# Routing the first four blocks of a graph-attention and mixture-of-experts layer one by one, and moving ScalarE's copy of a tile's result ahead of a silu

## The edit

`GROUPS` becomes (0), (1), (2), (3), (4, 5) ... (12, 13), (14), (15): blocks 2 and 3 were one group and are two, which makes eleven groups of ten. By the formulas for `STEP_OF` and `ROUTE_OF`, block 2's second norm moves from step 5 to step 4 and block 3's from 6 to 5; their routing moves from step 7, together, to steps 5 and 6, and their scatters from steps 8 and 9 to 6 and 7. The groups from (4, 5) on stay in their steps. In the second stage, ScalarE's `result(i - 1)` stands ahead of the silu of tile i's third chunk, not behind it.

```diff
-GROUPS = [(0,), (1,)] + [(b, b + 1) for b in range(2, NB - 2, 2)] + [(NB - 2,), (NB - 1,)]
+GROUPS = [(b,) for b in range(4)] + [(b, b + 1) for b in range(4, NB - 2, 2)] + [(NB - 2,), (NB - 1,)]
...
             for i in range(TILES):
                 for c, (p0, m) in enumerate(CHUNKS):
                     j = i * NC + c
+                    if c == 2 and i >= 1:
+                        result(i - 1)
                     sc.wait_ge(h1_done, j + 1)
                     wait(sc, hid_set, j - 1)
                     SCA.activation(act[j % 2][0:m, :], h1_ps[j % 2][0:m, :], ACT.Silu).then_inc(act_set, 1)
-                    if c == 2 and i >= 1:
-                        result(i - 1)
                     if j >= 1:
                         coarse(j - 1)
```

## What the kernel has to compute

```python
def gnn(inp, adj, W1, W2, W3):
    h1, h2, h3 = inp @ W1, inp @ W2, inp @ W3
    e = leaky_relu(einsum('bnd,bmd->bnm', h1, h2), 0.2)
    e = where(adj[None] > 0, e, -1e12)
    return relu(softmax(e, axis=-1) @ h3)

def ffn(x, router_w, w1, w2, w3):
    probs = softmax(x @ router_w.T)
    topk_probs, topk_idx = top_k(probs, 2)
    topk_probs = topk_probs / (sum(topk_probs, -1, keepdims=True) + 1e-09)
    gates = einsum('nk,nke->ne', topk_probs, one_hot(topk_idx, 8))
    h = silu(einsum('nc,ehc->neh', x, w1)) * einsum('nc,ehc->neh', x, w3)
    return einsum('ne,nec->nc', gates, einsum('neh,ech->nec', h, w2))

x = x + gnn(layernorm(x), adj, W1, W2, W3)
x = x + ffn(layernorm(x), router_w, w1, w2, w3)
```

## The kernel as it stood

| | before |
|---|---|
| median of 3 runs (lowest to highest) | 634.53 us (633.29 to 636.43) |
| the profiled execution, its span | 634.13 us, 632.4 us |
| busy PE, DVE, ACT, POOL | 447.7, 415.6, 313.2, 393.1 us |
| scatters to `sorted_rows` (POOL, L804) | 128 of 1011 ns mean, from 55.8 to 271.4 us |
| adds to `out_dram` (POOL, L829) | 156 of 1590 ns mean, first at 300.9 us |
| share of POOL in the chain that ended last | 35% (L829 27%, L804 7%) |
| VectorE's busy time in 60 to 200 us | 109.9 of 140 us |
| POOL's and TensorE's busy time in 300 to 500 us | 154.2 and 181.1 of 200 us |

### Its profile

The page is one execution under the profiler, slowest core; times in us unless marked ns, Lnnn a source line. Parts: engine busy times, 40 slices in busy tenths (PEclk is TensorE's granted clock), DMA queues, the critical chain, the costliest instruction groups (busy, mean ns, idle before and its releaser), DMA issues.

```text
span 632.4 us, 8200 instructions
## 1 busy us (share of the span) xinstructions
PE 447.7 (71%) x2123; PEld 341.2 (54%) x2123; DVE 415.6 (66%) x1243; ACT 313.2 (50%) x653; POOL 393.1 (62%) x315
## 2 busy tenths in 40 slices
PE   4577577767776330039988999999899998987920
PEld 3465466655655320027656667667677666765610
DVE  4899959788776778006757767767677676774720
ACT  3467576785677320015445555545555554553510
POOL 4313701756755577710777878788788784878765
PEclk9877877787778555559999999999999999998975
DMA  7604563552211123363587979789798797868532
GB/s 205 189 7 142 197 212 111 191 208 62 85 55 60 51 67 131 110 237 137 151 210 182 206 187 205 183 217 208 183 219 198 206 206 198 199 123 222 104 25 25
DMA packets 59598, 96.62 MB, mean 153 GB/s; under 512 B 7072, under 2 KB 44320, under 8 KB 53536
## 3 DMA queue, kind: packets, MB, share of 16 engines
q1 hardware_dynamic: 32992, 77.34, 37.2%
q0 software_dynamic: 26560, 18.76, 20.7%
HBM read 61.75 MB, written 34.33 MB: 152 GB/s over the span
## 4 chain that ended last, share of the span: by engine, by line
POOL 35%; issue 18%; DVE 15%; PE 13%; DMA 9%; ACT 8%; SPq 2%; POOLq 0%; ACTq 0%; DVEq 0%
POOL out_dram L829 27%; POOL sorted_rows L804 7%; DMA out_dram<-y_row,xt 6%; ACT rows L403 2%; PE ps L270 2%; PE ps L271 2%; PE ps L272 2%; PE ps L311 2%; DVE stats L535 2%; PE ps L314 1%; ACT att L458 1%; ACT xn L416 1%; PE ps L299 1%; DVE stats L553 1%; DVE row_sum L666 1%
## 5 line engine op out<-in xcount | busy, mean ns | idle before, releaser
L829 POOL DMA_INDIRECT out_dram<-y_row,xt x156 | 248.1, 1590 | 109.0 <-issue 45.7
L804 POOL DMA_INDIRECT sorted_rows<-rows,where x128 | 129.5, 1011 | 99.0 <-DVEq L629 61.8
L496 ACT ACTIVATE act<-ps 128x512 f32<-128x512 f32 (+1 forms) x117 | 69.8, 596 | 155.9 <-PE ps L272 155.9
L742 DVE TENSOR_TENSOR hid<-ps,act 128x512 f32<-128x512 f32 (+1 forms) x117 | 80.7, 690 | 99.7 <-PE ps L272 99.7
L270 PE MATMUL ps<-x_hi,w 128*128 128x512 f32 (+1 forms) x234 | 100.3, 429 | 1.9 <-DMA w<-split_w 1.9
L271 PE MATMUL ps<-x_lo,w 128*128 128x512 f32 (+1 forms) x234 | 93.4, 399 | 0.0
L272 PE MATMUL ps<-x_hi,w 128*128 128x512 f32 (+1 forms) x234 | 93.3, 399 | 0.0
L724 DVE TENSOR_TENSOR hid_lo<-hid,hid_hi 128x512 fp32r<-128x512 f32 (+1 forms) x117 | 80.3, 687 | 9.2 <-ACT hid_hi L483 9.2
L483 ACT ACTIVATE hid_hi<-hid 128x512 fp32r<-128x512 f32 (+1 forms) x117 | 72.7, 622 | 0.0
L270 PE MATMUL ps<-hid_hi,w 128*128 128x512 f32 (+1 forms) x117 | 49.3, 422 | 21.4 <-ACT y_sb L488 21.4
L346 PE MATMUL ps<-ident,xt 128*128 128x128 f32 x156 | 25.3, 287 | 44.6 <-DMA xt<-sorted_rows 44.6
(11 more groups left out here) (142 smaller groups left out, 756.2 us busy)
## 6 DMA issues: line engine op xcount, KB each, us to landing
w<-split_w SPq DMA_DIRECT2D x39, 1066.0 KB, 5.7
xt<-sorted_rows SPq DMA_DIRECT2D x39, 260.0 KB, 2.9
split_w<-w SPq DMA_DIRECT2D x8, 1066.0 KB, 4.9
w_raw<-weights_dram SPq DMA_DIRECT2D x8, 533.0 KB, 6.2
x_in<-x_dram SPq DMA_DIRECT2D x16, 256.0 KB, 5.4
out_dram<-x_in SPq DMA_DIRECT2D x16, 256.0 KB, 4.4
out_dram<-y_row,xt POOLq DMA_INDIRECT x156
sorted_rows<-fill SPq DMA_DIRECT2D x9, 260.0 KB, 4.2
```

The costliest lines, as they stand in the source:

```text
L496: SCA.activation(act[j % 2][0:m, :], h1_ps[j % 2][0:m, :], ACT.Silu).then_inc(act_set, 1)
L742: DVE.tensor_tensor(hid[j % 3][0:m, :], h3_ps[j % 2][0:m, :], act[j % 2][0:m, :], ALU.mult).then_inc(hid_set, 1)
L804: POOL.indirect_dma_start(out=sorted_rows, out_offset=bass.IndirectOffsetOnAxis(ap=where[k][r % SR][:, c:c + 1], axis=0), in_=rows[k][:, b ...
L829: POOL.indirect_dma_start(out=out, out_offset=bass.IndirectOffsetOnAxis(ap=xt[i % XR][:, g, C:C + 1].bitcast(i32), axis=0), in_=y_row[i % ...
```

## Timing with the edit

Change in run time: +0.84%.

The changed kernel takes 640.02 us (639.21 to 640.79), the kernel before 634.53 us, each over five runs; the ratio is 1.0084, with a 95% interval of 1.0068 to 1.01. It is 0.8% slower. The profiled execution took 639.21 us, its span is 637.5 us, 5.1 us more than before.

What follows compares the result with a forecast made beforehand. VectorE's step chain was taken to bound the first stage and GpSimd's adds the second: 634.5 + 6.3 (first stage) - 1.5 (copy) = 639.3 us, range 634.5 to 642.5.

Steps and rivals of the forecast that it cites:

- one more group to route on VectorE: First stage: VectorE's step chain bounds without a gap; steps 4 and 5 become like step 3, 6.3 us more.
- 6.3 us on the first stage: First stage, steps 3 to 9: two single-block steps (31.1 us) replace a light step and a pair's routing step (24.8 us).
- GpSimd's hole, filled by earlier scatters, buys nothing: First stage: blocks 2 and 3 scattered earlier, into GpSimd's 29.0 us hole, gain nothing.
- the copy is worth little: Second stage: GpSimd sets the end, so TensorE's gain becomes longer waits for rows; about 1.5 us gained.
- the 1.5 us forecast: Second stage: total gain from the moved copy, first result some 0.5 us earlier plus 1.2 us of later waits.
- The 20.2 us: Second stage: TensorE's wait for the copy over 36 tiles, which the change moves forward.
- an earlier first result: Second stage: the first result comes some 0.5 us earlier.
- GpSimd's waits for later ones: Second stage: GpSimd's waits for `y_row` after the first tile, 1.2 us of 30.8 us, counted as gained.
- The rival: Second stage: TensorE holds adds more; a third of 20.2 us gained, first-stage loss hidden in light steps, 628 us; faster 0.09.

## Afterwards

### Why the prediction was right, and which of its terms were off

**The main cause of the loss, as forecast: one more group to route on VectorE, in a stretch where VectorE has no slack.** With the four blocks routed alone and the copy left where it was, the kernel took 641.35 us against 635.17 (ratio 1.01, interval 1.007 to 1.013), so the loss of 0.8% lies there. Routing a group is a chain of some fifty small VectorE operations (1293 instructions on VectorE after, 1243 before), most of which wait for the one ahead of them, and it costs nearly the same for one block (four columns in most operations) as for two (eight). Rows of the kernel before, from VectorE's timeline, show it: two operations of a Newton step, for a single block and then for a pair.

```profile
47.67 0.16 DVE L568 TENSOR_TENSOR newton<-newton,var_eps 128x4 f32<-128x4 f32 x1
47.86 0.16 DVE L569 SCALAR_TENSOR_TENSOR rstd<-newton,rstd 128x4 f32<-128x4 f32 x1
...
97.69 0.17 DVE L568 TENSOR_TENSOR newton<-newton,var_eps 128x8 f32<-128x8 f32 x1
97.89 0.17 DVE L569 SCALAR_TENSOR_TENSOR rstd<-newton,rstd 128x8 f32<-128x8 f32 x1
```

An operation takes 0.16 us, one on twice the data 0.17 us, and from start to start it is 0.19 and 0.20 us. The Trainium skill, VectorE: DVE Perf Modes, in its section on the TRN2 errata, says that VectorE operations which read SBUF pay a fixed extra latency per instruction, and gives a measured fixed term of about 150 cycles at 0.96 GHz, which is, as an estimate, 0.156 us. The 0.16 and 0.17 us of these rows agree with that page. By the starts in VectorE's timeline of the kernel before, all that belongs to a group (second norm, routing, places) takes 9.6 us for single blocks (0 and 1, in step 3, one pass of the first stage's loop) and 10.9 us for pairs (in step 7). Two single blocks instead of a pair thus add an estimated 8.3 us (2 x 9.6 - 10.9) to VectorE, and 7.5 us reach the end of the stage: the scatters of blocks 10 and 11 begin at 217.03 us, not at 209.52. With three of four Newton steps taken out of the two lone groups (3.5 us of VectorE), they began at 213.73 us, VectorE still waited for no other engine in these steps, and the time was 637.69 us, a ratio of 1.0038 where the changed kernel has 1.0084.

**The forecast put 6.3 us on the first stage; it was 7.5.** The sum was built by moving the pattern of steps by two and putting two steps like step 3 (31.1 us) for a light step and one with a pair's routing (24.8 us). Steps 4 and 5 took 15.7 and 15.9 us, 0.5 us more than twice the 15.6 us of step 3. The next four steps, which repeat the pattern of four steps before, took 0.4 us more than those, and steps 10 to 15 took 0.6 us more in all; against that the trace reached step 4 some 0.4 us earlier. The mechanism was right and the term 1.2 us short.

**That GpSimd's hole, filled by earlier scatters, buys nothing, held.** GpSimd had waited 29.0 us for the first pair's places; blocks 2 and 3 are now scattered in that time, and it still waited 29.43 us, ahead of blocks 4 and 5, and 9.67 us ahead of blocks 10 and 11, and the last 48 scatters followed without a break, 60.9 us in both kernels. With the scatters of blocks 2 and 3 held back by two steps, the ratio was 1.0093 (1.0063 to 1.0122), that of the changed kernel within the intervals.

**That the copy is worth little, since GpSimd bounds the second stage, held, and more clearly than it was argued.** Alone it gave a ratio of 0.9997 (0.9968 to 1.0026), which has room for the 1.5 us forecast and for nothing at all. With two of a tile's four adds left out, the same move took the kernel from 608.93 to 580.25 us, 28.7 us, in one run of each. There TensorE took 7.94 and 7.15 us a tile; in the full kernel GpSimd's adds take 8.4 us a tile before and after (325.9 and 325.3 us from the first add of 39 tiles to the last), so it stays behind TensorE with and without the move. So the gain is real on TensorE and lost in the full kernel: TensorE waits 27.4 us for rows between 300 and 600 us (10.1 before), because a tile's rows may be loaded only when the adds of six tiles before it have landed. The 20.2 us that the prediction took for TensorE's wait were too few, though; with half of the adds left out each wait cost it 0.8 us a tile (7.94 less 7.15), where the row shows 0.56.

**What the copy gave in the traces.** The forecast had 0.5 us from an earlier first result and 1.2 us from GpSimd's waits for later ones, 1.5 us in all. From the last scatter to the first add the changed kernel takes 1.7 us less (27.89 us of waiting, not 29.57), but in this run TensorE's granted clock also rose to its upper level 4.4 us after the stage's first product, and 5.9 us after it in the kernel before. Over all traces this wait is 28.1 to 30.6 us with the copy behind the silu and 27.9 to 28.8 us with it ahead, so the size of that gain isn't shown. From the first add to the last the changed kernel gained 0.7 us: GpSimd waited some 3.5 us less for results (with a wait of 4.8 us in the kernel before that was most likely for one, though the profile names no releaser) and 3.5 us less for SyncE's permission to add, the 0.3 us stood behind more of its adds (1.4 us more), and its adds took longer, 253.0 us in all against 248.1. The forecast had left out that wait of 4.8 us, the shorter waits for permission and the longer adds. Thirty adds of over 1.7 us stand in the changed kernel and 15 in the kernel before. With the copy ahead there were 27 when it was moved alone, 23 with fewer Newton steps and 24 with the scatters held back; with the routing changed alone there were 17. What lengthens them wasn't isolated.

**Some of the closeness is luck.** The forecast of 639.3 us lies 0.7 us from the measured 640.02. The first stage lost 1.2 us more than its term, and in the two traces the rest came out 0.8 us better than its term. The second error is smaller than what separates traces of the same second stage: with the copy ahead, the time from the first add to the last was 325.3, 327.0, 322.6 and 326.2 us.

**The rival**, that adds are held by TensorE more than the waits show and the routing hides in light steps, 628 us, fell on both halves: the copy alone gave a ratio of 0.9997, and of the 8.3 us added to VectorE 7.5 us were not hidden.

### What to carry to other kernels

Here the cost of small VectorE chains went by the number of instructions much more than by their width: splitting a group in two cost nearly a whole second chain (an estimated 8.3 us, where a chain is 9.6), so a group is split only where its earlier result shortens the path to the end, and that is read from who waits last, not from a hole on another engine. A wait on a busy engine is worth removing when that engine bounds the stage; the test is to thin out the work of the engine that is thought to bound (here half of the adds) and to see whether the same edit then pays (28.7 us, against nothing that shows in the full kernel). Where matmuls overlap, as they do in these rows, the price of a stall is read from start to start, with and without it (0.8 us a tile), not from the idle time that the row shows (0.56 us).

### What the runs showed of the hardware

In this kernel TensorE paid twice for a long wait. In the changed kernel it waited 3.8 us for a tile's rows, and the granted clock of the next 4 us was 0.57 in the mean, for the most part the lower of its two levels (1.2 and 2.4 GHz), before it was full again. The same stands behind five more of its waits for rows (0.57 to 0.65), and behind one in the kernel before (4.5 us, then 0.59). Busy time by engine in four stretches of the changed kernel (us from the start: length, PE, PEld, DVE, ACT, POOL, then PEclk, DMA share, GB/s):

```profile
371.00:376.00 5.00, 4.95 (x24) 3.52 (x22) 3.58 (x7) 3.29 (x7) 2.61 (x2) 1.00 0.41 40
376.00:380.00 4.00, 0.27 (x2) 0.27 (x3) 1.61 (x5) 0.00 (x0) 3.14 (x2) 1.00 0.50 152
380.00:384.00 4.00, 4.00 (x14) 3.14 (x13) 1.05 (x2) 1.60 (x3) 3.23 (x3) 0.57 1.05 301
384.00:388.00 4.00, 4.00 (x21) 3.09 (x20) 2.13 (x4) 2.42 (x5) 3.69 (x2) 1.00 0.88 260
```

In 4 us it did 14 matmuls, then 21. A faster TensorE that outruns its rows so lost part of its gain to the clock; over 400 to 500 us the granted clock is 0.97 after and 1.00 before. No cost of it shows in the kernel's time, as GpSimd bounds that stage: the copy alone gave a ratio of 0.9997.

VectorE's small operations begin about 0.2 us apart where each waits for the one ahead, and about 0.08 us apart where it doesn't, as in these rows of the kernel before:

```profile
44.27 0.17 DVE L519 TENSOR_TENSOR apart<-stats 128x4 f32<-128x4 f32 x1
44.36 0.16 DVE L520 TENSOR_TENSOR mean<-stats 128x4 f32<-128x4 f32 x1
44.43 0.16 DVE L521 TENSOR_TENSOR squares<-stats 128x4 f32<-128x4 f32 x1
44.63 0.17 DVE L522 TENSOR_SCALAR mean<-mean 128x4 f32<-128x4 f32 x1
```
